# Loads in thirds of a pair, a seven-deep ring, and scratch transfers issued by ScalarE, in an image tower with a delta-rule memory

**Profiler page.** How to read it: one execution, slowest core, us unless ns; L and a number is a source line. 1 busy time by engine, 2 the same in 40 slices (tenths; PEclk the granted TensorE clock), 3 DMA queues, 4 the chain that set the end, 5 groups by cost and what they waited for, 6 DMA issues and landing times.

```text
span 577.4 us, 9582 instructions; the slowest of 8 cores (566.9 to 577.4 us)
## 1 busy us (share of the span) xinstructions
PE 438.3 (76%) x3846; PEld 268.2 (46%) x3846; DVE 206.2 (36%) x504; ACT 132.6 (23%) x361; POOL 92.0 (16%) x169
## 2 busy tenths in 40 slices
PE   0462999858799698878659989895999887587543
PEld 0131877825444444434336545453655446455442
DVE  0010022104753123454223354742244555327642
ACT  0010111000112333121107412131742121433100
POOL 0000000003001113140010250410124140116001
PEclk9875999969879799798859999997999897779756
DMA  8999999999899989989967998999789700000010
GB/s 247 328 330 335 337 341 285 287 321 324 298 300 316 338 305 334 322 236 334 308 235 231 300 351 277 340 340 332 282 255 339 285 15 15 2 0 1 15 22 7
DMA packets 30130, 142.46 MB, mean 247 GB/s; under 512 B 14420, under 2 KB 16405, under 8 KB 21141
## 3 DMA queue, kind: packets, MB, share of 16 engines
q1 hardware_dynamic: 30086, 141.84, 74.4%
HBM read 140.65 MB, written 1.18 MB: 246 GB/s over the span
## 4 chain that ended last, share of the span: by engine, by line
PE 44%; DMA 22%; DVE 15%; SPq 7%; POOL 6%; issue 3%; ACT 2%; POOLq 0%; DVEq 0%; ACTq 0%
PE PS L385 39%; DMA xt<-in_x 19%; SPq L344 5%; POOL region L886 5%; PE PS L388 4%; DMA i_scratch<-region 2%; DVE probs L1349 2%; SPq L310 2%; DVE region L1136 1%; ACT region L756 1%; DVE region L1142 1%; PE PS L601 1%; DVE region L1233 1%; DVE region L1245 1%; DVE region L1243 1%
## 5 line engine op out<-in xcount | busy, mean ns | idle before, releaser
L385 PE MATMUL PS<-w_kv,xt 128*64 128x384 f32 x768 | 161.9, 548 | 68.7 <-DMA xt<-in_x 68.7
L385 PEld LDWEIGHTS PS<-w_kv,xt 128*64 128x64 f32 x768 | 50.9, 148 | 126.0 <-DMA xt<-in_x 70.5
L385 PE MATMUL PS<-region 64*64 64x64 f32 (+6 forms) x1256 | 87.9, 292 | 13.2 <-DVE region L1269 9.3
L385 PEld LDWEIGHTS PS<-region 64*64 64x64 f32 (+4 forms) x1256 | 77.6, 164 | 19.8 <-issue 17.4
L856 ACT ACTIVATE probs<-PS,nmax 32x64 f32<-32x64 f32 x64 | 19.6, 306 | 201.8 <-DVE nmax L1343 201.0
L1333 DVE TENSOR_TENSOR pair_kT<-PS,params 96x256 f32<-96x256 f32 x32 | 13.5, 420 | 127.9 <-PE PS L385 127.5
L883 POOL TENSOR_TENSOR region<-region,powers 128x1 f32<-128x1 f32 (+1 forms) x32 | 6.3, 198 | 274.1 <-DVE region L1136 115.3
L886 POOL TENSOR_TENSOR region<-region,powers 128x1 f32<-128x1 f32 (+1 forms) x36 | 47.5, 1319 | 2.9 <-DVE region L1205 0.4
L385 PE MATMUL PS<-w_q,xt 128*32 128x192 f32 x768 | 45.5, 341 | 0.0
L971 POOL COPY x_own<-xt 128x48 f32<-128x48 f32 x64 | 14.2, 274 | 192.7 <-DMA xt<-in_x 138.4
L385 PE MATMUL PS<-cw,region 128*128 128x512 f32 (+3 forms) x96 | 36.7, 511 | 0.0
(11 more groups left out here) (154 smaller groups left out, 506.8 us busy)
## 6 DMA issues: line engine op xcount, KB each, us to landing
w_kv<-in_Wkv SPq DMA_DIRECT2D x32, 2304.0 KB, 12.6
w_q<-in_Wq SPq DMA_DIRECT2D x32, 1152.0 KB, 14.9
xt<-in_x SPq DMA_DIRECT2D x32, 384.0 KB, 12.1
region<-in_w SPq DMA_DIRECT2D x3, 2304.0 KB, 39.7
params<-in_params SPq DMA_DIRECT2D x1, 1217.0 KB, 19.3
cw<-in_kqvT SPq DMA_DIRECT2D x1, 1152.0 KB
region<-in_folds SPq DMA_DIRECT2D x1, 608.0 KB, 20.4
region<-in_w0T SPq DMA_DIRECT2D x1, 579.0 KB, 32.2
```

The costliest lines, as they stand in the source:

```text
L385: return nc.tensor.matmul(dst, lhsT, rhs, start=first, stop=last)
```

**Old kernel.**

| what | value |
|---|---|
| time, median of 3 runs | 582.41 us (581.32 to 606.12) |
| the profiled execution's own time, and its span | 579.18 us, 577.4 us |
| spans of the eight cores | 566.9 to 577.4 us |
| TensorE busy | 438.3 us (76%) |
| VectorE, ScalarE, GpSimd busy | 206.2, 132.6, 92.0 us |
| granted TensorE clock, this core | 0.872 |
| moved by DMA | 142.46 MB, mean 247 GB/s |
| chain that ended last | PE 44%, DMA 22%, VectorE 15%, SyncE's queue 7%, GpSimd 6% |

**Reference program.**

```python
q, k, v = [einsum('bnf,nfd->bnd', flat, W) + b for W, b in ((Wq, bq), (Wk, bk), (Wv, bv))]   # b 64, n 64, f 768, d 192
attn = einsum('nbc,cnd->bnd', softmax(einsum('bnd,cnd->nbc', q, k) / sqrt(192)), v)
att = layernorm(attn) * ln_g + ln_b + flat @ p1_w + p1_b
h = softmax(chain_of_five_linear_maps(att) + att @ p2_w + p2_b)
# a memory of 12 heads for each image, updated position by position (s = 64 steps)
k, v, q = [ln(xn @ W.T + 0.1 * mlp(xn)) for W, mlp in ...]          # xn: two layernorms of h
def step(M, k_t, v_t, q_t):
    out_t = M @ q_t
    kn = k_t / (norm(k_t) + 1e-6)
    coef = M @ kn + lr * (M @ kn - v_t)
    return M - outer(coef, kn), out_t
h = h + gate(h) * (out @ Wo.T)
h = h + layernorm(ffn(layernorm(h)))
```

**Change tried.**

- A pair is loaded as three thirds (two of its six 128-row pieces each), as one x transfer and one weight transfer per third, into a ring of seven buffers; TensorE waits for each third, and the ring's slot is free when the third's queries are done and x is copied.
- `x_own` has two buffers and `kv` three; the copy into `x_own` is one GpSimd instruction per third.
- The transposition of the probabilities and the product with the values run one step later, except for the last pair.
- The store and gather of `n_scratch`, the store and gather of `i_scratch` and the output store are issued by ScalarE for the earlier chunks; the last chunk's (and some of chunk 2's) stay on SyncE.
- Chunks 0 to 2 start three rounds later, chunk 2 leaves out three empty rounds, and its rounds 32 to 34 run beside the last chunk. The last chunk uses other PSUM banks in its first rounds.
- Row statistics: one power over two columns in place of two powers and four small steps; the negated maximum in one reduction; the normalization in two instructions in place of three.

```diff
+THIRDS = 3
+RING = 7
+LAG = 3
+KV_COLS, THIRD_COLS = 8 * ATT, 12 * ATT
 T32 = 32
-AT_SCORES, AT_PT, AT_ATTN = 0, 64, 192
+AT_SCORES, AT_PT, AT_ATTN = 0, 384, 192
...
+        LAST_BANKS = {"attn": 1, "proj": 2, "xT": 0, "mod": 2, "gate": 1}
+        MORE_BANKS = {"attn": 4, "proj": 5, "xT": 4, "mod": 5, "gate": 4}
+
+        def bank_of(j, stage):
+
+            return (LAST_BANKS if j == CHUNKS - 1 else MORE_BANKS)[stage]
...
-        w_kv = [sb(f"w_kv{i}", [P, 2, 2, CH, ATT]) for i in range(2)]
-        w_q = [sb(f"w_q{i}", [P, 2, CH, ATT]) for i in range(2)]
-        xt = [sb(f"xt{i}", [P, CH, P]) for i in range(2)]
-        x_own = sb("x_own", [P, CH, P])
-        kv = [sb(f"kv{i}", [P, 2 * ATT]) for i in range(2)]
+        w_in = [sb(f"w_in{i}", [P, THIRD_COLS]) for i in range(RING)]
+        xt = [sb(f"xt{i}", [P, 2, P]) for i in range(RING)]
+        x_own = [sb(f"x_own{i}", [P, CH, P]) for i in range(2)]
+        kv = [sb(f"kv{i}", [P, 2 * ATT]) for i in range(3)]
...
+            both = []
+            for j in range(CHUNKS):
+                at = POINTS * (step - CPAIRS) + point - ROUNDS * j
+                r = at if j == CHUNKS - 1 else at - LAG
+                if j == CHUNKS - 2:
+                    r = BESIDE_LAST.get(at, LENGTH) if step >= PAIRS else DENSE[r] if r >= 0 else r
+                if 0 <= r < LENGTH:
+                    both.append((j, r))
...
-        BESIDE_LAST = {35: 39, 36: 40, 39: 41, 41: 42, 44: 43, 47: 44, 49: 58, 52: 45, 53: 46, 59: 47, 60: 48, 61: 49, 62: 50, 65: 51, 68: 52}
+        BESIDE_LAST = {35: 32, 36: 33, 37: 34, 40: 39, 41: 40, 43: 41, 45: 42, 47: 43, 49: 44, 51: 58, 53: 45, 54: 46, 59: 47, 60: 48,
+                       61: 49, 62: 50, 65: 51, 68: 52}
+        DENSE = [r for r in range(32) if r not in (11, 20, 22)]
...
+            def load(n):
+
+                if n >= RING:
+                    sp.wait_ge(S["third_mm"], n - RING + 1)
+                    sp.wait_ge(S["own_copied"], n - RING + 1)
                     settled(sp)
-                sp.dma_start(w_kv[t % 2][:, :, :, :, :], d["Wkv"][t]).then_inc(S[f"kv_in{t % 2}"], 16)
-
-            def load_rest(t):
-
-                if t >= 2:
-                    sp.wait_ge(S["own_q_mm"], t - 1)
-                    sp.wait_ge(S["own_copied"], t - 1)
-                    settled(sp)
-                sp.dma_start(xt[t % 2][:, :, :], d["x"][t]).then_inc(S[f"x_in{t % 2}"], 16)
-                sp.dma_start(w_q[t % 2][:, :, :, :], d["Wq"][t]).then_inc(S[f"q_in{t % 2}"], 16)
-
-            def load_pair(t):
-                load_kv(t)
-                load_rest(t)
-
-            load_pair(0)
+                t, u = divmod(n, THIRDS)
+                sp.dma_start(xt[n % RING][:, :, :], d["x"][t, u]).then_inc(S[f"in{n % RING}"], 16)
+                sp.dma_start(w_in[n % RING][:, :], d["W"][t, u]).then_inc(S[f"in{n % RING}"], 16)
+
+            for n in range(3):
...
-                if r == 25:
+                if r == 25 and j == CHUNKS - 1:
 
                     sp.wait_ge(S["n16_ready"], j + 1)
                     settled(sp)
                     sp.dma_start(n_dram.rearrange("h r s -> r h s"), n16).then_inc(S["n_stored"], 16)
-                if r == 26:
+                if r == 26 and j == CHUNKS - 1:
...
+            for t in range(STEPS):
+                nexts = [n for n in range(THIRDS * t + RING, THIRDS * (t + 1) + RING) if 15 <= n < THIRDS * PAIRS]
+                between(t, 0)
+                between(t, 1)
+                for n in nexts[0:2]:
+                    load(n)
+                between(t, 2)
+                for n in nexts[2:3]:
+                    load(n)
+                between(t, 3)
...
+                if k % 2 == 0:
+                    pe.wait_ge(S[f"in{n % RING}"], (n // RING + 1) * 32)
                 for e in range(2):
-                    last = mm(PS[64 * e:64 * e + 64, 0, 0:2 * ATT], xt[t % 2][:, k, 64 * e:64 * e + 64],
-                              w_kv[t % 2][:, e, :, k, :], k == 0, k == CH - 1)
+                    at = (k % 2 * 2 + e) * 2 * ATT
+                    last = mm(PS[64 * e:64 * e + 64, 0, 0:2 * ATT], xt[n % RING][:, k % 2, 64 * e:64 * e + 64],
+                              w_in[n % RING][:, at:at + 2 * ATT], k == 0, k == CH - 1)
...
+                pe.wait_ge(S["qkT_ready"], 2 * min(a + 2, PAIRS))
+                turn(PS[:, 2, AT_PT:AT_PT + 2 * T32], probs[:, :], 2 * T32).then_inc(S["pt_mm"], 1)
...
+                if 0 <= b < PAIRS - 1:
+                    turn_probs(b)
                 if 0 <= a < PAIRS:
                     scores(a)
                 between(t, 1)
                 if t < PAIRS:
+                    own_queries(t, 0)
+                    own_queries(t, 1)
+                if t < PAIRS:
                     kv_chunk(t, 4)
                     kv_chunk(t, 5)
-                    own_queries(t, 0)
+                if 0 <= b < PAIRS - 1:
+                    attend(b)
+                if t == PAIRS:
+                    turn_probs(PAIRS - 1)
+                between(t, 2)
+                if t < PAIRS:
                     own_queries(t, 2)
-                if 0 <= a < PAIRS:
-                    turn_probs(a)
-                if t < PAIRS:
-                    own_queries(t, 4)
-                between(t, 2)
-                if 0 <= a < PAIRS:
-                    attend(a)
+                if t == PAIRS:
+                    attend(PAIRS - 1)
...
+                if r == 26 and j < CHUNKS - 1:
+
+                    act.wait_ge(S["n16_ready"], j + 1)
+                    settled(act)
+                    act.dma_start(n_dram.rearrange("h r s -> r h s"), n16).then_inc(S["n_stored"], 16)
+                if r == 28 and j < CHUNKS - 1:
+                    act.wait_ge(S["n_stored"], 16 * (j + 1))
+                    settled(act)
+                    act.dma_start(blocks, n_dram.rearrange("h (b c) s -> (h b) c s", c=BLK)).then_inc(S["gather_done"], 16)
+                if r == 33 and j < CHUNKS - 2:
+
+                    act.wait_ge(S["d_ready"], j + 1)
+                    settled(act)
+                    act.dma_start(i_dram.rearrange("h (b c) t -> (h b) c t", c=BLK), inv).then_inc(S["inv_stored"], 16)
+                if r == 35 and j < CHUNKS - 2:
+                    act.wait_ge(S["inv_stored"], 16 * (j + 1))
+                    settled(act)
+                    act.dma_start(d16, i_dram.rearrange("h r t -> r h t")).then_inc(S["scatter_done"], 16)
+                if r == 53 and j < CHUNKS - 2:
+                    act.wait_ge(S["res_ready"], j + 1)
+                    settled(act)
+                    act.dma_start(out[j], res).then_inc(S["out_done"], 16)
...
+            def copy_probs(a):
+
+                act.wait_ge(S["pt_mm"], a + 1)
+                need(act, "attn_mm", a)
+                act.activation(probsT[:, :], PS[:, 2, AT_PT:AT_PT + 2 * T32], ACT.Copy).then_inc(S["pt_copied"], 1)
+
             for t in range(STEPS):
-                a = t - 1
+                a, b = t - 1, t - 2
                 between(t, 0)
+                if 0 <= b < PAIRS - 1:
+                    copy_probs(b)
...
-                    rp = rstd_parts
-                    pool.wait_ge(S["cvar_ready"], j + 1)
-                    add(rp[:, 0:1], cvar[:, 1:2], eps[:, 0:1], "c1")
                     pool.wait_ge(S["c1"], j + 1)
-                    power(rp[:, 1:2], rp[:, 0:1], root[:, 0:1], "c2")
-                    pool.wait_ge(S["c2"], j + 1)
-                    pool.tensor_tensor(rp[:, 2:3], rp[:, 1:2], rp[:, 1:2], ALU.mult).then_inc(S["c3"], 1)
-                    pool.wait_ge(S["c3"], j + 1)
-                    pool.tensor_tensor(rp[:, 3:4], rp[:, 2:3], cvar[:, 1:2], ALU.mult).then_inc(S["c4"], 1)
-                    pool.wait_ge(S["c4"], j + 1)
-                    add(rp[:, 4:5], rp[:, 3:4], eps[:, 0:1], "c5")
-                    pool.wait_ge(S["c5"], j + 1)
-                    power(rp[:, 5:6], rp[:, 4:5], root[:, 0:1], "crstd_ready")
+                    power(rstd_parts[:, 2:4], rstd_parts[:, 0:2], root[:, 0:2], "crstd_ready")
...
+            def copy_own(t, u):
+
+                n = THIRDS * t + u
+                pool.wait_ge(S[f"in{n % RING}"], (n // RING + 1) * 32)
+                need(pool, "p1_mm", t // CPAIRS - 1)
+                pool.tensor_copy(x_own[t // CPAIRS % 2][:, 2 * u:2 * u + 2, :].rearrange("p c (b t) -> p c t b", t=CHUNK)[:, :, 2 * (t % CPAIRS):2 * (t % CPAIRS) + 2, :],
+                                 xt[n % RING][:, :, :].rearrange("p c (e b) -> p c e b", e=2)[:, :, :, 0:OWN]).then_inc(S["own_copied"], 1)
 
             for t in range(STEPS):
                 for point in range(POINTS):
                     between(t, point)
 
-                    if t < PAIRS and point == 0:
-                        copy_own(t)
+                    if t < PAIRS and point < THIRDS:
+                        copy_own(t, point)
...
```

(100 more changed lines are left out.)

88 lines of the change are left out of this document (39 added, 49 removed).

**After the run.** The kernel now needs 11.2% more time.

The changed kernel takes 646.75 us as median of 4 runs (645.05 to 650.9), against 582.7 us for the kernel before (now the median of four runs, 581.32 to 606.12): the ratio is 1.112, with a 95% interval of 1.105 to 1.119. The forecast was 554 us. The profiled execution has a span of 649.1 us on its slowest core (639.6 to 649.1 over the eight), 71.7 us more than the 577.4 us before.

A forecast was written before the change was run, and what follows sets the result against it. The prediction took the kernel to be bound by streaming 142 MB up to about 460 us, then by a serial tail. It summed 582 - 23 (stream) - 4 (last pair) - 3 + 2 (tail) = 554 us, range 536 to 573.

The forecast's parts named there:

- both causes [of the holes]: Stream: transfer queue standing 84.9 us behind VectorE's n16 reduction, and 14.07 us waiting for x after copies into single x_own.
- The stream's rate: Stream up to about 460 us: mean rises from 308 to 325 GB/s, 29.4 slices instead of 31, saving 23 us.
- The last pair: Pair 30's to pair 31's transposition, 13.2 us: only the last third remains when the last bytes land, saving 4 us.
- The tail: From pair 31's probabilities to the final result, 87.9 us: 3 us saved, 2 us back for chunk 2's moved work.
- Chunk 2's rounds 32 to 34: Tail: chunk 2's inversion and update move beside the last chunk, costing 2 us.
- the 3 us forecast for the shorter statistics: Tail: one of two serial powers (0.56 us each) and about six steps of 0.2 to 0.4 us go.
- The strongest way to the other side: Memory saturated at 308 GB/s, 1 KB pieces cost some, chunk 2's work stretches tail 10 us: about 590 us; no separate chance.

**Why the prediction was wrong.**

**The main cause.** The small scratch transfers were handed to ScalarE's queue. Two of the four kinds, the store of `n_scratch` and the gather of `i_scratch`, go in 1536 pieces of 64 bytes. Beside the load queue they now landed in 29 to 33 us, where the store had taken 2.7 and 2.9 us and the gather 12.8 and 17.3 us. ScalarE and VectorE, which work in order, stood at these landings (48.4 us, none before, and 50.6 us, 19.4 before); TensorE stopped, the ring ran dry, and the stream itself stopped: 123.9 us of the last chain are four such landings, and the span grew by 71.7 us, 65.9 of them ahead of the last pair's softmax. With these two kinds in 768-byte pieces, issuer and ring unchanged (this permutes the scratch contents, and leaves the amount of work), the kernel took 576.45 us instead of 646.75; with the issuer alone put back, 593.69 us; with the issuer alone changed in the kernel before, 618.85 us instead of 582.19. The landings of the eight scratch transfers of chunks 0 and 1 add up to 75 us before, 136 us after, 72 us with the large pieces, 95 us with the issuer put back, and 105 us with the issuer alone changed: the times stand in the same order.

**The step that failed: "the change removes both causes [of the holes]: ScalarE issues those transfers".** Before, SyncE's queue stood still for 84.9 us in total ahead of the store of `n_scratch`, and the prediction took this for pure loss of the stream. Two things were wrong in that. First, 54.5 of the 84.9 us are one wait in the last chunk, and 10.8 us another that began at 450.5 us, when the last load had just been issued; only two waits, of 10.3 and 9.3 us, could hold loads back. Second, the waits had a use: while SyncE waits it queues no loads, so none, or 1,152 KB, were outstanding when the store was issued, and it landed in 2.9 and 2.7 us. With nothing changed but the issuer, the same store in the kernel before met 3,840 and 2,688 KB and landed in 22.1 and 19.3 us; in the changed kernel it met 4,864 and 3,712 KB and landed in 29.8 and 29.1 us. The prediction priced the wait that went, and did not ask how long a 96 KB transfer lands beside a full queue, nor who would stand at its semaphore now. The landings in the trace before hinted at it: the gather of `i_scratch` took 17.3 and 12.8 us beside the stream, 3.3 and 2.7 us after it.

The Trainium skill, "DMA: Bandwidth & Descriptors", section "Queues, rings and completion order", says that each DMA engine takes turns between the queue rows with work, a packet of descriptors at a time. The runs fit this, if more pieces mean more turns: a transfer of 96 pieces per engine took 29.1 us beside the ring, one of 8 pieces per engine 9.0 us. Its section "Issuing engines are not separate DMA queues" says that starting DMAs from several engines saves only the sequencer's time for starting them. Here that saving came with a store that took ten times as long to land, and a gather that took about twice as long.

**The stream's rate: near once the holes are gone, the gain smaller.** 325 GB/s was forecast in place of 308. The changed kernel has 318 GB/s from 100 to 245 us (314 before), and with 768-byte pieces it holds 322 to 327 GB/s between 300 and 400 us; the mean over slices 2 to 31 of 40 is then 322. x in 1 KB pieces cost nothing that shows. Of the 23 us forecast, with 768-byte pieces the last load landed 459.8 - 444.9 = 14.9 us earlier, and pair 31's softmax came 484.4 - 470.4 = 14 us earlier. So the term was real, smaller than counted, and buried under the landings. How it divides between the issuer, the ring and the second `x_own` was not run.

**The last pair: 4 us forecast, about none.** From the last exponential of pair 30 to that of pair 31 is 550.3 - 537.9 = 12.5 us in the changed kernel and 484.4 - 470.4 = 14.0 us before; from the issue of the last weights to the latter it is 34.0 us, against 34.4. The forecast took the last bytes for what pair 31 waits for. They landed 484.4 - 459.8 = 24.6 us ahead of its last exponential before, and 470.4 - 444.9 = 25.5 us with the 768-byte pieces: arriving in thirds saved nothing there.

**The tail: 1 us shorter forecast, 5.8 us longer measured** (98.8 against 93.0 us from pair 31's last exponential to the end). Chunk 2's rounds 32 to 34, moved beside the last chunk, were priced at 2 us; the table that moves them shifts its later rounds too. With the old places for chunk 2's rounds, and the 768-byte pieces kept, this stretch fell from 101.5 to 89.8 us, and the kernel took 565.95 us. The 89.8 against 93.0 us fit the 3 us forecast for the shorter statistics, but these were not run alone.

**The strongest way to the other side** was named as saturated memory and a longer tail, 590 us. The rate was never the trouble; the tail's part was right in kind, and by far the smaller one. The way that came true was not named.

What stays open: what the landing of some 9 us that even large pieces need beside a full queue is made of, how the 53 us that go with the issuer (646.75 - 593.69) divide between the wait placed on ScalarE and the longer landing on a queue of its own, and whether it is the number of the pieces, their size or their places in memory that lengthens it. A depth of four thirds in place of seven shortened the stores to 13.5 and 5.6 us but the gathers only to 25.4, and left the kernel at 613.4 us; what sets the gathers apart is open too.

**What to carry to other kernels.**

A small transfer on which in-order engines wait is not freed by a queue of its own: beside a deep prefetch on another queue the same bytes landed in 29.1 us as 96 small pieces per engine and in 9.0 us as 8 larger ones. Before moving one, read its landing time with and without the stream, count its pieces, and make them large. And a wait that seems to hold up a prefetch may be what keeps the DMA engines clear for the transfer behind it; another issuer takes that away, and so does a deeper ring (with the issuer put back and the ring of seven kept, 4,992 and 6,272 KB were outstanding when the store was issued). When reading such a wait, leave out the part that falls where nothing is left to load.

**What the runs showed that was not expected.**

- A store of 96 KB landed in 2.5 to 29.8 us with the same bytes and pieces, depending on the queue that it was put on and on the loads beside it.
- On the load queue a transfer waits for what is ahead of it. With SyncE as the issuer and seven thirds, the two kinds of store landed in 16.9 to 21.7 us, each 0.3 to 1.1 us after the last load that was outstanding at its issue. On ScalarE's queue, with the 64-byte pieces made 768 bytes, all transfers beside the stream landed in 8.3 to 10.9 us, before the last load that was outstanding at their issue (13.2 to 19.0 us). The first store in 64-byte pieces landed in 29.8 us, long after that load (15.7 us).
- After a stop of 25 us TensorE ran at a granted clock of 0.50 while it was busy again, from 334 to 340 us, and at 0.97 in the next stretch.
